# The down product of an expert pair moved in front of the next pair's gate and up

## The edit

In a group, PE's order becomes: down of the previous group's pair 1, gate and up of pair 0; then the 128-column work (merge, token transposes, gated transposes, the shared gate and up); then down of pair 0, gate and up of pair 1; then again the 128-column work, with the shared transposes and the shared down. Each pair's token row product now waits for the copy of that pair's gated transposes, since the two share a bank. The shared turns go to the shared down bank (`ps_d[1]`), no longer to the tokens' bank (`ps_xt`). ACT and DVE take the same order, and a pair's down weights are refilled further back in ACT's order.

```diff
 # PE
-                turn_tokens_of_pair(j, 0)
+                if not first:
+                    down_pair(*before, 1)
+                gate_and_up(0)
+                if not first:
+                    merge_pair(j - 1, 1)
+                turn_tokens(j, thirds, r, 1)
+                turn_gated(0)
+                if first:
+                    down_shared(LEAD - 1)
+                elif shared:
+                    for w in range(2):
+                        shared_product(*before, w)
+                turn_tokens_of_pair(j, 0)
+                down_pair(j, thirds, r, 0)
+                gate_and_up(1)
                 if shared and not first:
-                    for w in range(2):
-                        shared_product(j - 1, thirds - (r == 0), (r + 2) % 3, w)
-                    merge_pair(j - 1, 1)
-                gate_and_up(0)
-                if not shared:
-                    merge_pair(j - 1, 1)
-                if shared:
-                    pe.wait_ge(xT_ready[1], j + 1)
-                    if not first:
-                        turn_shared(j + (LEAD - 1))
-                turn_gated(0)
-                if shared:
+                    turn_shared(j + (LEAD - 1), ps_d[1])
+                merge_pair(j, 0)
+                if not last:
+                    turn_tokens(j + 1, thirds + (r + 1) // 3, (r + 1) % 3, 0)
+                turn_gated(1)
+                if shared and not first:
                     down_shared(j + (LEAD - 1))
-                down_pair(0)
                 turn_tokens_of_pair(j, 1)
-                if not last:
-                    turn_tokens(j + 1, thirds + (r + 1) // 3, (r + 1) % 3, 0, shared_done)
-                merge_pair(j, 0)
-                gate_and_up(1)
-                if not last:
-                    turn_tokens(j + 1, thirds + (r + 1) // 3, (r + 1) % 3, 1, shared_done)
-                turn_gated(1)
-                down_pair(1)
+                if last:
+                    down_pair(j, thirds, r, 1)
+                    merge_pair(j, 1)
 # ACT
+                if not first:
+                    pair_out(j - 1, 1)
+                silu(j, 0, 0)
+                turned_tokens(j, 1)
+                if not (first or last):
+                    fill_matrix(act, j + 1, (r + 1) % 3, 0, 2)
                 if shared:
                     silu(j + (LEAD - 1), 2, 1)
...
+                pair_out(j, 0)
+                silu(j, 1, 0)
+                if not last:
+                    turned_tokens(j + 1, 0)
+                    fill_matrix(act, j + 1, (r + 1) % 3, 1, 2)
 # DVE
+                columns(0)
+                gated(j, 0, 0)
+                if not first:
+                    merged_out(j - 1, thirds - (r == 0), (r + 2) % 3, 1)
+                turn_copy(j, 0, ps_ht)
+                columns(1)
...
+                    gated(j + (LEAD - 1), 2, 1)
                 same_tokens(j, r, 0)
+                gated(j, 1, 0)
...
+                    turn_copy(j + (LEAD - 1), 2, ps_d[1])
+                merged_out(j, thirds, r, 0)
+                turn_copy(j, 1, ps_ht)
                 same_tokens(j, r, 1)
```

More of the change, by code:

```diff
@@ L805, in shared_out, with group, pair_out @@
                 act.activation(yS[:, place, :], ps_d[1][:, :], ACT.Copy).then_inc(yS_ready, 1)
-            def group(j, thirds, r, left=LEAD):
+            def group(j, thirds, r, left=LEAD, first=False):
                 last, shared = left == 0, 2 <= left < GROUPS - 1
-                def pair_out(u):
-                    act.wait_ge(d_ready[u], j + 1)
-                    need(act, m_ready[u], j)
+                def pair_out(n, u):
+                    act.wait_ge(d_ready[u], n + 1)
+                    need(act, m_ready[u], n)
                     act.activation(y[u][:, :], ps_d[0][:, :], ACT.Copy).then_inc(y_out[u], 1)
-                    if left > u:
-                        fill_matrix(act, j + 1 + u, (r + 1 + u) % 3, 1 - u, 2)
+                if not first:
[4 more added lines that the diff above has]
+                    fill_matrix(act, j + 1, (r + 1) % 3, 0, 2)
                 if shared:
                     silu(j + (LEAD - 1), 2, 1)
-                silu(j, 0, 0)
+                if first:
+                    store_late(2)
+                pair_out(j, 0)
[3 more added lines that the diff above has]
+                    fill_matrix(act, j + 1, (r + 1) % 3, 1, 2)
+                else:
+                    pair_out(j, 1)
                 if shared:
@@ L822, in group @@
                     shared_out(j + (LEAD - 1), (r + 2) % 3)
-                pair_out(0)
-                if left == GROUPS - 1:
-                    store_late(2)
-                if not last:
-                    turned_tokens(j + 1, 0)
-                silu(j, 1, 0)
-                if not last:
-                    turned_tokens(j + 1, 1)
-                pair_out(1)
             def shared_turn_copy(t):
@@ L849, in _ @@
                 act.wait_ge(x2_stored[i], turned_stores(i))
-            for u in range(2):
-                turned_tokens(0, u)
+            turned_tokens(0, 0)
             for j in range(3):
-                group(j, 0, j, left=GROUPS - 1 - j)
+                group(j, 0, j, left=GROUPS - 1 - j, first=j == 0)
             with act.Fori(0, (SHARED - 4) // 3) as i:
@@ L1204, in group, with columns @@
             def group(j, thirds, r, shared=True, first=False):
-                for u in range(2):
+                def columns(u):
+                    need(dve, same_ready[u], j)
                     dve.tensor_copy(tok_col[u][:, :], pair_tok[:, bass.ds(j * 2 + u, 1)]).then_inc(tok_col_ready[u], 1)
@@ L1209, in group @@
                     dve.tensor_copy(wcol[r][u][C:P, :], xg[r][u][C:P, bass.ds(j * 4 + (D + 2 * u + 1), 1)]).then_inc(wcol_ready[u], 1)
+                columns(0)
[4 more added lines that the diff above has]
+                columns(1)
+                if first:
+                    shared_residual(2)
+                elif shared:
+                    gated(j + (LEAD - 1), 2, 1)
                 dve.wait_ge(tok_col_ready[0], j + 1)
                 same_tokens(j, r, 0)
+                gated(j, 1, 0)
                 if shared and not first:
-                    gated(j + (LEAD - 1), 2, 1)
-                if not first:
[L1215 to L1221, removed]
+                    turn_copy(j + (LEAD - 1), 2, ps_d[1])
+                merged_out(j, thirds, r, 0)
+                turn_copy(j, 1, ps_ht)
                 dve.wait_ge(tok_col_ready[1], j + 1)
                 same_tokens(j, r, 1)
-                merged_out(j, thirds, r, 0)
-                gated(j, 1, 0)
-                turn_copy(j, 1, ps_ht)
             before = seq.n
@@ L1420, in shared_product, with turn_shared @@
                 ins.then_inc(ready, 1)
-            def turn_shared(t):
+            def turn_shared(t, ps):
                 pe.wait_ge(gu_ready[2], t + 1)
@@ L1426, in turn_shared @@
                     need(pe, guT_ready[2], t)
+                else:
+                    pe.wait_ge(yS_ready, t)
                 for c in range(IC):
-                    ins = pe.transpose(ps_xt[:, c * P:(c + 1) * P], chunk(gu[2][:, :], c, IC), ident[:, :])
+                    ins = pe.transpose(ps[:, c * P:(c + 1) * P], chunk(gu[2][:, :], c, IC), ident[:, :])
                 ins.then_inc(gu_turned[2], 1)
@@ L1437, in down_shared, with turn_tokens @@
                 ins.then_inc(d_ready[2], 1)
-            def turn_tokens(j, thirds, r, u, shared_done):
+            def turn_tokens(j, thirds, r, u):
                 pe.wait_ge(xg_full[r][u], thirds * 16 + 16)
                 if u == 0:
-                    pe.wait_ge(guT_ready[2], shared_done)
                     need(pe, xT_ready[1], j)
@@ L1456, in _ @@
             late_product(1, 0)
-            turn_shared(0)
+            turn_shared(0, ps_xt)
             late_product(1, 1)
@@ L1461, in _ @@
             move_best(1)
-            turn_shared(1)
+            turn_shared(1, ps_xt)
             pe.wait_ge(tok_ready, 2)
@@ L1466, in _ @@
             down_shared(1)
-            turn_shared(2)
+            turn_shared(2, ps_xt)
             pe.wait_ge(idx_ready, 2)
@@ L1472, in turn_tokens_of_pair @@
                 pe.wait_ge(tok_col_ready[u], j + 1)
-                need(pe, same_ready[1 - u], j + u)
+                pe.wait_ge(guT_ready[u], j + 1)
                 pe.matmul(ps_tok[:, :], tok_col[u][:, :].to_broadcast([P, P]), ident[:, :],
@@ L1482, in group, with weights_in @@
             def group(j, thirds, r, last=False, shared=True, first=False):
-                shared_done = j + LEAD if shared else SHARED + LEAD
-                def weights_in(u, k):
+                before = (j - 1, thirds - (r == 0), (r + 2) % 3)
+                def weights_in(thirds, r, u, k):
                     pe.wait_ge(w_full[(2 * r + u) % SLOTS][k], thirds * (2 * FILL) + FILL * ((2 * r + u) // SLOTS + 1))
@@ L1490, in gate_and_up @@
```

(47 more changed lines are left out.)

## What the kernel has to compute

```python
x = x + attn(layernorm(x))            # a linear recurrence over 2 x 1024 tokens, width 512
xf = layernorm(x)[...]                # 2048 tokens, the input of the expert block
logits = xf @ w_router.T              # 64 experts, the best 4 of each token
x_ec = xf[tok_ec]                     # 64 token places for each expert
g = silu(einsum('ech,ehi->eci', x_ec, w_gate))     # 512 -> 384
u = einsum('ech,ehi->eci', x_ec, w_up)
y = einsum('eci,eih->ech', g * u, w_down)          # 384 -> 512
combined = zeros_like(xf).at[tok_ec].add(y * w_ec)
combined += (silu(xf @ w_sh_gate) * (xf @ w_sh_up)) @ w_sh_down    # the shared expert
x = x + combined
```

## Where the time went without the edit

| what | before |
|---|---|
| time, median of 3 runs | 776.95 us |
| profiled execution: time, span | 776.5 us, 774.4 us |
| PE busy | 715.0 us (92%) |
| DVE, ACT, POOL busy | 328.6, 151.5, 225.5 us |
| PE on the chain that ended last | 75% |
| memory traffic | 203.35 MB, mean 263 GB/s |

### One profiled run, no edit

One profiled execution on the slowest core, in us unless ns is written; L12 is line 12 of the kernel. 1 busy time (PEld: TensorE's weight loads), 2 busy tenths in 40 slices (PEclk: granted clock), 3 DMA queues, 4 the chain that ended last, 5 costly groups with the idle time before them and its releaser, 6 DMA issues.

```text
span 774.4 us, 9932 instructions
## 1 busy us (share of the span) xinstructions
PE 715.0 (92%) x3229; PEld 435.0 (56%) x3229; DVE 328.6 (42%) x839; ACT 151.5 (20%) x244; POOL 225.5 (29%) x234
## 2 busy tenths in 40 slices
PE   3999997799999898999999999999999999999883
PEld 2799977689988754444444444444344444444331
DVE  6787489568777672222222223222222222222220
ACT  6722223232110301111111111111111111111110
POOL 5445464134546222122021122121121220202111
PEclk9999999599999799999999999999999999999997
DMA  8110018300039998999999999999999999999913
GB/s 329 32 54 1 1 57 272 134 0 1 14 129 408 411 347 294 325 362 334 388 327 361 381 367 327 394 351 375 367 340 374 368 358 392 337 351 382 389 28 41
DMA packets 78883, 203.35 MB, mean 263 GB/s; under 512 B 9299, under 2 KB 9427, under 8 KB 78336
## 3 DMA queue, kind: packets, MB, share of 16 engines
q1 hardware_dynamic: 46592, 123.89, 42.3%
q10 hardware_dynamic: 23184, 57.42, 19.3%
q0 software_dynamic: 9072, 21.59, 12.1%
HBM read 178.92 MB, written 24.12 MB: 262 GB/s over the span
## 4 chain that ended last, share of the span: by engine, by line
PE 75%; DVE 14%; issue 1%; ACT 1%; POOL 0%; DVEq 0%; ACTq 0%; POOLq 0%
PE bank L1496 22%; PE bank L1517 11%; PE bank L1285 10%; PE bank L1418 9%; PE bank L1435 5%; PE bank L1307 4%; PE bank L1480 4%; PE bank L1507 3%; PE bank L1447 2%; PE bank L1474 2%; DVE gu L1139 1%; DVE guT L1144 1%; DVE key L1014 1%; PE bank L1332 1%; DVE best L1013 1%
## 5 line engine op out<-in xcount | busy, mean ns | idle before, releaser
L1496 PE MATMUL bank<-w_sb,xT 128*64 128x384 f32 x1024 | 172.2, 489 | 0.0
L582 POOL DMA_INDIRECT out_dram<-ym,midx x32 | 51.4, 1606 | 327.7 <-issue 208.1
L1496 PEld LDWEIGHTS bank<-w_sb,xT 128*64 128x64 f32 x1024 | 70.6, 137 | 102.6 <-issue 102.2
L1139 DVE TENSOR_TENSOR gu<-sg,bank 128x384 f32<-128x384 f32 x48 | 26.5, 553 | 190.5 <-PE bank L1496 137.5
L1517 PE MATMUL bank<-w_sb,guT 128*64 128x512 f32 x384 | 89.5, 601 | 11.7 <-DVE guT L1144 11.7
L1418 PE MATMUL bank<-sh_sb,xS 128*128 128x384 f32 x208 | 69.2, 486 | 0.0
L1196 DVE TENSOR_SCALAR shared_tok<-bank,tok_col 64x64 f32<-64x64 f32 x32 | 9.3, 290 | 120.5 <-PE bank L1474 115.1
L1517 PEld LDWEIGHTS bank<-w_sb,guT 128*64 128x64 f32 x384 | 24.7, 136 | 62.3 <-issue 47.2
L800 ACT ACTIVATE sg<-bank 128x384 f32<-128x384 f32 x48 | 23.6, 491 | 152.0 <-PE bank L1496 106.7
L1418 PEld LDWEIGHTS bank<-sh_sb,xS 128*128 128x128 f32 x208 | 38.5, 190 | 24.1
L1435 PE MATMUL bank<-sh_sb,guT 128*128 128x512 f32 x96 | 45.2, 606 | 0.0
(11 more groups left out here) (182 smaller groups left out, 1198.7 us busy)
## 6 DMA issues: line engine op xcount, KB each, us to landing
w_sb<-in_L_ffn_w_gate SPq DMA_DIRECT2D x128, 384.0 KB, 6.4
w_sb<-in_L_ffn_w_up SPq DMA_DIRECT2D x128, 384.0 KB
w_sb<-in_L_ffn_w_down ACTq DMA_DIRECT2D x116, 384.0 KB
w_sb<-in_L_ffn_w_down SPq DMA_DIRECT2D x12, 384.0 KB
ring<-in_L_attn_x SPq DMA_DIRECT2D x14, 256.0 KB, 3.3
xS<-xt_dram SPq DMA_DIRECT2D x13, 256.0 KB, 8.2
xt_dram<-xwT ACTq DMA_DIRECT2D x12, 256.0 KB, 3.4
out_dram<-yS POOLq DMA_DIRECT2D x4, 768.0 KB
```

What stands on the lines that cost most here:

```text
L582: pool.indirect_dma_start(out=out[:, :], out_offset=bass.IndirectOffsetOnAxis(ap=midx[r][u][:, :], axis=0), in_=ym[u][:, :], in_offset=Non ...
L1139: dve.tensor_tensor(gu[n][:, :], sg[n][:, :], ps_u[u][:, 0:I], ALU.mult).then_inc(gu_ready[n], 1)
L1496: ins = pe.matmul(ps[e * C:(e + 1) * C, 0:I], xT[u][:, c, e * C:(e + 1) * C], gate_up(r, u, e, w)[:, c, :], start=(c == 0), stop=(c == KC ...
```

## A guess before measuring

PE was taken to bound the expert stage: 1.1 us saved a group, 14.5 us over 13 full groups, plus about 2 us from the start and the two groups without shared work. 777 less 16.5 gives 760.5 us, range 753 to 771.

## Measured

Faster: a run takes 3.4% less time than it did.

The changed kernel took 750.62 us, the median of four runs (747.18 to 757.93), against 776.88 us before (median of four runs too): a ratio of 0.9663, with a 95% interval of 0.958 to 0.9747. It is faster by about 26 us; the forecast was 16.5 us, and the range ended at 753.

A forecast was written before the change was run, and what follows sets the result against it.

The forecast's parts named there:

- What bounds the stage: Expert stage: PE bounds it, waiting only 0.17 and 0.65 us in a 30.47 us full group, clock granted in full.
- The waits were sized by the idle shown: Full group: PE's waits for DVE's gated values and the copy of pair 1's turned values leave the path, saving 0.82 us.
- The changes of width: Full group: changes between 64- and 128-column work are halved, at 0.1 us or a little more each, some 0.3 us saved.
- No new waits in full groups: Full groups: no new PE waits expected, as the silu, the copies and the merged rows each get more time.
- has room: Weight stream: moves 362 GB/s, some 375 asked; its queue waits 177.8 us for PE's slots, so it can supply more.
- The forecast feared such waits in each group: Strongest opposite case: PE waits for weights each group, over 1 us beyond the saving, about 785 us; slower by over 1%: 0.07.
- The start and the last groups: Start and the two groups without shared work, where the new row product waits for its copy: about 2 us more saved.

## Looking back

### Why the direction was right and the size was not

The main cause of the 26 us: PE (TensorE), which bounds the expert stage, needs 28.03 us for a full group (one with shared work) in place of 30.47, and 13 such groups make 31.7 us. The arithmetic is the same. Of the 2.44 us, about 1.7 are waits for DVE (VectorE) that the new order covers, and 0.73 are changes between 64- and 128-column work that it saves. The forecast had 0.82 and 0.3 for the two.

- **What bounds the stage: right.** The timeline had PE almost without idle, at full granted clock, and the time fell with PE's group.

- **The waits were sized by the idle shown, 0.82 us a group: this is the step that failed most.** They cost about 1.7 us. With the gated transposes put back close behind their gate and up, and no other change, a group took 28.79 us: 0.76 us more, where the profile shows 0.17 of idle. With a wait put back for DVE's copy of the turned gated values, the blocks beside it cost 0.96 us more, of which 0.74 showed. The rest sits in lengths: token transposes in front of a wait took 0.78 us from start to start against 0.47 (0.1 of it is the change of width, which the merge bears in the other order), and gated transposes right behind a wait about 0.45 against 0.35. Conversely, moving just one merge into the gap of the kernel before took 0.56 us from a group that showed 0.17 us of idle there. The sign was in the trace of before: with and without a bracket, the gated transposes began 0.71 us after the end of their gate and up.

 The Trainium skill, "TensorE: Matmul & The Clock Gate", section "Step-by-step: what each phase is for", says that a matmul's drain overlaps the fill of the next one and shows only where nothing follows. The traces agree: the row of the shared transposes is 0.61 us long in both places, but in a full stream the next block starts 0.44 us after their start, and in front of a wait all of the 0.61 us passes first.

- **The changes of width were sized at 0.3 us a group: the kind was right, the size wrong.** Four of them went, so even the forecast's own 0.1 us each makes 0.4. With the short row products put between the down product and the gate and up, which brings four changes back and no wait, a group took 28.76 us, 0.73 us more. With a 2.6 us shared product there, two changes cost 0.39 us. So each costs 0.18 to 0.2 us, whatever stands between. The forecast took its 0.1 from the token transposes' row, 0.74 us behind a gate and up against 0.64 elsewhere, and that much holds: the merge's row is longer by the same there, 1.12 us against 1.02 in the changed kernel, with no wait near it. What it left out shows in part in the block in front of a change: the shared down product took 2.67 us from start to start right in front of the 64-column work, and 2.57 with a row product between. The Trainium skill, "TensorEngine Tiling (Array Packing)", section "Key Properties", says: "Changing tiling mode (not just tile) drains the TensorE". The two runs agree, and give the price here.

- **The three parts close the sum:** 0.73 for the widths, 0.76 for the gated values, 0.96 for the copy make 2.45 us, against 2.44 us measured between the two kernels. All three were measured by putting a part back into the changed kernel, one at a time.

- **"No new waits in full groups": right.** No full group in the changed kernel's timeline has a wait of PE.

- **The weight stream "has room": right for full groups, wrong at the end.** With a large part of the down weights not refilled the groups stayed at 28.04 us, so the rate doesn't slow them. But the stream fell behind group by group: the weight queue waited 63.0 us for PE from 390 to 490 us, 16.7 from 490 to 590 and not at all behind 590, where the kernel before still had 61.0 us of such waits from 640 to 720. In the profiled execution PE then waited 1.70 and 4.68 us for up weights in the groups without shared work, and lost 2.4 us more to a granted clock of 0.53 behind the long wait. With the lighter stream these waits were gone, PE's stage took 433.2 us instead of 442.3, and the median was 743.74 us, against 750.62. Groups that were 0.39 us longer, with the shared product moved and all weights refilled, had no such wait either: the stage took 438.1 us. So the last 0.39 us saved in a group brought nothing there, as far as one traced execution of each can tell. How often the other runs of the changed kernel had these waits isn't known, since only one was traced; it is a likely part of their spread from 747.2 to 757.9 us. The forecast feared such waits in each group, at over 1 us a group net; over 13 groups that would have been about 790 us and not the 785 it named.

- **The start and the last groups were to give about 2 us net: too little.** In the profiled execution the first group and the last two gave 5.4 us apart from what the weight waits took (the stage was 28.0 us shorter; 9.1 us of waits, less 31.7 from the full groups).

- **What follows PE's last merge had no term.** The span ended 15.1 us after PE instead of 10.55, and 4.6 us of the gain went there. The last two merges now start 6.43 us apart instead of 11.97, but the additions of their rows into the output follow one another and start 11.09 us apart, so that this chain, no longer PE, ends the kernel.

### What to carry to other kernels

Read a wait from where the waiting instruction starts. If it starts at the same distance behind a block whatever stands between (here 0.71 us after the end of each gate and up), it waits there, with or without idle in brackets, since the row before a wait covers more time than in a full stream. Compare the same block from start to start at two places; the difference is there to be taken by work that needs nothing from the wait. Keep matmuls of one column width together. When PE gets faster, look at the stages where the weights are used up fastest (here the groups without shared work) and at what follows PE's end, for that is where gain was given back.

### What was not expected of the hardware

- A change between 64- and 128-column loads on PE cost 0.18 to 0.2 us, in two runs with different work between (28.76 and 28.42 us a group against 28.03).
- A wait of PE cost 0.1 to 0.4 us more than the idle that the profile shows for it; one that cost about 0.3 us showed no idle at all.
- After PE had waited 4.68 us for weights the granted clock was 0.53, and 16 instructions took 5.13 us in place of 2.75.
- The stream of weights and rows moved 370 to 388 GB/s over stretches of 30 us with PE never idle, against 339 to 373 before.
